# Causal masks in half-row matmuls and a new step order in an attention loop

## What was changed

The mask product of all 128 rows, two for each score unit (one for each half of the heads), becomes four of 64 rows: in the rows of each half first a product over the last 128 columns with the mask's rows of one half of the diagonal tile, then one over 64 columns with the other's. The stationary operand is a 64-row slice of a small table, half_id, and the masks are stored in the order that this wants; this adds constants that GpSimd makes at the start. The attention loop gets a new list, and the last pass keeps the old one, without the steps of the next sequence.

```diff
@@ -58,7 +58,7 @@
 CB = CAP // P
 NBLOCK = TOKENS * TOPK // P + E
 BLANK = E * RB + 3 * TOPK
-N_CONSTS, N_EARLY, N_IDENT = 24, 22, 4
+N_CONSTS, N_EARLY, N_IDENT = 34, 32, 3
 SKIP = 1 << 24
 EPS = 1e-5
 MAGIC = float(0x5F3759DF)
@@ -80,27 +80,39 @@
 
 
 ORDER = [
+    ("s1", 0, 0), ("rankC",), ("gate", 0), ("s1", 0, 1), ("s1", 0, 2), ("gate", 1), ("gth", 0), ("s1", 0, 3),
+    ("s1", 0, 4), ("copy", 0), ("copy", 1), ("up", 0), ("s1", 0, 5), ("gth", 1), ("negsplit", 0), ("s1", 1, 0),
+    ("up", 1), ("scat", 0), ("s1", 1, 1), ("negT", 0), ("copy", 2), ("scat", 1), ("lnA",), ("gate", 2), ("s1", 1, 2),
+    ("gth", 2), ("placeV",), ("s1", 1, 3), ("lnB",), ("gate", 3), ("up", 2), ("ent2",), ("s2", 0, 0), ("s2", 0, 1),
+    ("gth", 3), ("copy", 3), ("lnC",), ("up", 3), ("s2", 0, 2), ("s2", 0, 3), ("s1", 1, 4), ("xT", 0), ("xT", 1),
+    ("s1", 1, 5), ("xT", 2), ("xT", 3), ("s1", 2, 0), ("vr", 0), ("negsplit", 1), ("s1", 2, 1), ("s1", 2, 2),
+    ("scat", 2), ("qk", 0), ("s2", 0, 4), ("negT", 1), ("scat", 3), ("s1", 2, 3), ("s1", 2, 4), ("av", 0, 0),
+    ("s1", 2, 5), ("qk", 1), ("s2", 1, 0), ("s1", 3, 0), ("qk", 2), ("part0", 0), ("s2", 1, 1), ("negsplit", 2),
+    ("s2", 1, 2), ("av", 0, 1), ("av", 0, 2), ("part0", 1), ("s2", 1, 3), ("s1", 3, 1), ("vr", 1), ("negT", 2),
+    ("s1", 3, 2), ("s2", 1, 4), ("av", 0, 3), ("vr", 2), ("avT", 0), ("s1", 3, 3), ("s1", 3, 4), ("vr", 3),
+    ("s1", 3, 5), ("negsplit", 3), ("s2", 2, 0), ("av", 1, 0), ("s2", 2, 1), ("negT", 3), ("s2", 2, 2), ("av", 1, 1),
+    ("s2", 2, 3), ("av", 1, 2), ("av", 1, 3), ("s2", 2, 4), ("route",), ("avT", 1), ("qk", 3), ("s2", 3, 0),
+    ("rank",), ("s2", 3, 1), ("av", 2, 0), ("s2", 3, 2), ("av", 2, 1), ("s2", 3, 3), ("av", 2, 2), ("exps",),
+    ("rankA",), ("av", 2, 3), ("down", 0), ("s2", 3, 4), ("avT", 2), ("down", 1), ("av", 3, 0), ("av", 3, 1),
+    ("av", 3, 2), ("rankB",), ("av", 3, 3), ("down", 2), ("part0", 2), ("avT", 3), ("down", 3), ("stack", 0),
+    ("part0", 3), ("oproj", 0), ("stack", 1), ("oproj", 1),
+]
+
+LAST_ORDER = [
     ("rankC",), ("gate", 0), ("placeV",), ("copy", 0), ("scat", 0), ("s1", 0, 0), ("gth", 0), ("up", 0), ("s1", 0, 1),
-    ("copy", 1), ("scat", 1), ("s1", 0, 2), ("gate", 1), ("s1", 0, 3), ("s1", 0, 4), ("gth", 1), ("up", 1), ("lnA",),
+    ("copy", 1), ("scat", 1), ("s1", 0, 2), ("gate", 1), ("s1", 0, 3), ("s1", 0, 4), ("gth", 1), ("up", 1),
     ("gate", 2), ("s1", 0, 5), ("negsplit", 0), ("gth", 2), ("s1", 1, 0), ("up", 2), ("s1", 1, 1), ("copy", 2),
-    ("ent2",), ("negT", 0), ("scat", 2), ("copy", 3), ("scat", 3), ("gate", 3), ("lnB",), ("lnC",), ("gth", 3), ("up", 3), ("s2", 0, 0), ("s2", 0, 1), ("s2", 0, 2), ("s1", 1, 2), ("xT", 0),
-    ("xT", 1), ("xT", 2), ("s1", 1, 3), ("xT", 3), ("s1", 1, 4), ("s2", 0, 3), ("vr", 0), ("qk", 0), ("vr", 1),
-    ("s1", 1, 5), ("negsplit", 1), ("part0", 0), ("s2", 0, 4), ("qk", 1), ("negT", 1), ("s1", 2, 0),
-    ("s1", 2, 1), ("av", 0, 0), ("av", 0, 1), ("part0", 1), ("s1", 2, 2), ("s2", 1, 0), ("av", 0, 2), ("av", 0, 3),
-    ("s1", 2, 3), ("s1", 2, 4), ("s1", 2, 5), ("avT", 0), ("qk", 2), ("s2", 1, 1),
-    ("s2", 1, 2), ("negsplit", 2), ("s2", 1, 3), ("part0", 2), ("qk", 3), ("s2", 1, 4), ("negT", 2),
-    ("s1", 3, 0), ("s1", 3, 1), ("part0", 3), ("av", 1, 0), ("av", 1, 1), ("av", 1, 2),
-    ("av", 1, 3), ("s1", 3, 2), ("s2", 2, 0), ("s1", 3, 3), ("vr", 2), ("s1", 3, 4), ("s2", 2, 1),
-    ("avT", 1), ("s2", 2, 2), ("s2", 2, 3), ("vr", 3), ("s1", 3, 5), ("negsplit", 3), ("route",),
-    ("s2", 2, 4), ("negT", 3), ("av", 2, 0), ("av", 2, 1), ("av", 2, 2), ("av", 2, 3), ("s2", 3, 0),
-    ("s2", 3, 1), ("avT", 2), ("stack", 0), ("s2", 3, 2), ("s2", 3, 3), ("rank",), ("s2", 3, 4),
-    ("exps",), ("stack", 1), ("down", 0), ("down", 1), ("rankA",), ("av", 3, 0), ("av", 3, 1), ("av", 3, 2),
-    ("av", 3, 3), ("avT", 3), ("rankB",), ("down", 2), ("down", 3), ("oproj", 0), ("oproj", 1),
...
 ]
-
-
-def attention_steps(with_next):
-    return [s for s in ORDER if with_next or s[0] not in NEXT_STEPS]
 
 
 def last_steps(order):
...
@@ -227,6 +238,7 @@
         cos_t = in_gu([P, SEQ])
         sin_t = in_gu([P, SEQ])
         ident_r = sb("ident_r", [P, P], F32R)
+        half_id = sb("half_id", [P, 3 * HALF], BF16)
         mask_qk = sb("mask_qk", [P, P], BF16)
         mask_kq = sb("mask_kq", [P, P], BF16)
         before = sb("before", [P, P], BF16)
@@ -327,8 +339,7 @@
             return b * TIMES[name] + k + 1
 
         block = stack.enter_context(nc.Block())
-        body = attention_steps(True)
-        tail = last_steps(attention_steps(False))
+        body, tail = ORDER, last_steps(LAST_ORDER)
 
 
 
...
-            zeros_kept(NEG, 0, 1, -1)
-            const(pool.tensor_copy(mask_qk[:], tri_f[:]))
-            zeros_kept(NEG, 0, -1, 1)
-            const(pool.tensor_copy(mask_kq[:], tri_f[:]))
+            const(pool.memset(half_id[:], 0.0))
+            const(pool.memset(tri_f[:], 0.0))
+            for a in range(2):
+                const(pool.affine_select(out=tri_f[:, 0:HALF], in_=tri_f[:, 0:HALF], compare_op=ALU.not_equal, fill=1.0,
+                                         base=-HALF * a, pattern=[[-1, HALF]], channel_multiplier=1))
+            const(pool.tensor_copy(half_id[:, HALF:2 * HALF], tri_f[:, 0:HALF]))
+            for a in range(2):
+                rows = slice(HALF * a, HALF * (a + 1))
+                zeros_kept(NEG, -HALF * a, 1, -1)
+                const(pool.tensor_copy(mask_qk[rows, :], tri_f[rows, :]))
+                zeros_kept(NEG, HALF * a - HALF, -1, 1)
+                const(pool.tensor_copy(mask_kq[rows, :], tri_f[rows, :]))
             zeros_kept(1.0, 0, 1, -1)
             const(pool.tensor_copy(before[:], tri_f[:]))
             assert made[0] == N_EARLY
@@ -969,11 +987,13 @@
                         rows, h = slice(HALF * a, HALF * a + KROWS), 2 * g + k0 + k
                         nc.tensor.matmul(ps[:, a, k * n:(k + 1) * n], q_st[rows, h, i * P:(i + 1) * P],
                                          k_st[rows, h, 0:n], start=(k == 0), stop=False, skip_group_check=True)
-                for a in range(2):
-                    dst = ps[:, a, 0:nk * n].rearrange("p (k n) -> p k n", n=n)[:, :, n - P:n]
-                    ins = nc.tensor.matmul(dst, identb[:],
-                                           mask_qk[:].rearrange("p (o n) -> p o n", o=1).broadcast_to([P, nk, P]),
-                                           start=False, stop=True, skip_group_check=True)
+                for r in range(2):
+                    for a in range(2):
+                        rows, m = slice(HALF * a, HALF * (a + 1)), P - HALF * r
+                        dst = ps[:, a, 0:nk * n].rearrange("p (k n) -> p k n", n=n)[:, :, n - m:n]
+                        ins = nc.tensor.matmul(dst, half_id[rows, HALF - HALF * r:3 * HALF - HALF * r],
+                                               mask_qk[rows, 0:m].rearrange("p (o n) -> p o n", o=1).broadcast_to([HALF, nk, m]),
+                                               start=False, stop=(r == 1), skip_group_check=True)
                 ins.then_inc(pe["s1"], 1)
 
             def negT(b, step, env):
@@ -1000,16 +1020,20 @@
                         rows = slice(HALF * a, HALF * a + MROWS)
                         nc.tensor.matmul(ps[:, a, lo:lo + n], k_st[rows, h, kt * P:(kt + 1) * P],
                                          q_st[rows, h, kt * P:SEQ], start=(lo == 0), stop=False, skip_group_check=True)
-                for a in range(2):
-                    if u < 2:
-                        dst, rhs = ps[:, a, 0:P], mask_kq[:]
-                    else:
-                        if u < 4:
-                            dst = ps[:, a, :].rearrange("p (k n) -> p k n", n=P)[:, 0:NT:3, :]
+                for r in range(2):
+                    for a in range(2):
+                        rows, m = slice(HALF * a, HALF * (a + 1)), HALF * (r + 1)
+                        rhs = mask_kq[rows, P - m:P]
+                        if u < 2:
+                            dst = ps[:, a, 0:m]
                         else:
-                            dst = ps[:, a, :].rearrange("p (k n) -> p k n", n=2 * P)[:, :, 0:P]
-                        rhs = mask_kq[:].rearrange("p (o n) -> p o n", o=1).broadcast_to([P, 2, P])
-                    ins = nc.tensor.matmul(dst, identb[:], rhs, start=False, stop=True, skip_group_check=True)
+                            if u < 4:
+                                dst = ps[:, a, :].rearrange("p (k n) -> p k n", n=P)[:, 0:NT:3, 0:m]
+                            else:
+                                dst = ps[:, a, :].rearrange("p (k n) -> p k n", n=2 * P)[:, :, 0:m]
+                            rhs = rhs.rearrange("p (o n) -> p o n", o=1).broadcast_to([HALF, 2, m])
+                        ins = nc.tensor.matmul(dst, half_id[rows, HALF - HALF * r:3 * HALF - HALF * r], rhs,
+                                               start=False, stop=(r == 1), skip_group_check=True)
```

(24 more changed lines are left out.)

## The program it belongs to

```python
xn = layernorm(x)                                  # x: 16 x 512 x 256, f32
q, k, v = xn @ Wq.T, xn @ Wk.T, xn @ Wv.T          # 16 heads of 16
q, k = rope(q, k)
scores = where(causal, -inf, q @ k.T * 16 ** -0.5) # 512 x 512 per head
attn = softmax(scores) @ v @ Wo.T
top4 = top_k(softmax(xn @ router_w.T + router_bias), 4)   # of 32 experts, renormed
moe = sum over top4 of weight * down_e(silu(gate_e(xn)) * up_e(xn))
shared = (silu(xn @ sgate_w.T) * (xn @ sup_w.T)) @ sdown_w.T
out = x + attn + moe + shared
```

## The kernel as it stood

| | before |
|---|---|
| time, median (three runs) | 2210.15 us |
| profiled execution: time, span | 2212.25 us, 2210.4 us |
| busy over the span: TensorE, VectorE, ScalarE, GpSimd | 83%, 63%, 36%, 32% |
| busy from 724 to 828 us: TensorE, VectorE, ScalarE, GpSimd | 91.28, 66.27, 39.47, 32.53 us |
| granted TensorE clock in that window | 0.90 |
| mask products of s1 (line 974) | 768, 127.1 us busy, mean 249 ns |
| VectorE's row maxima (line 723) | 384, 392.7 us busy, mean 1044 ns |

### Profiler output for the unedited kernel

One profiled execution on the slowest core, in us unless ns is written; L12 is line 12 of the kernel. 1 busy time (PEld: TensorE's weight loads), 2 busy tenths in 40 slices (PEclk: granted clock), 3 DMA queues, 4 the chain that ended last, 5 costly groups with the idle time before them and its releaser, 6 DMA issues. The chain is left out here.

```text
span 2210.4 us, 40408 instructions
## 1 busy us (share of the span) xinstructions
PE 1840.5 (83%) x10417; PEld 1113.6 (50%) x10418; DVE 1387.2 (63%) x3462; ACT 803.0 (36%) x1667; POOL 705.7 (32%) x704
## 2 busy tenths in 40 slices
PE   5898899988989889898888989879699999999400
PEld 2354454545545444454444545444487878878300
DVE  5666567675676666667666676653466656656487
ACT  2333333343333434333343333423244444444200
POOL 5312213232131321314223142220255555555300
PEclk8998899999999899999999999887799999999755
DMA  6160633606335062451624516168455555555399
GB/s 136 50 111 23 118 45 80 105 20 124 42 83 100 25 122 32 95 90 35 119 31 99 89 36 117 24 146 230 139 169 170 171 157 171 165 156 170 106 346 329
DMA packets 171114, 253.03 MB, mean 114 GB/s; under 512 B 24757, under 2 KB 120894, under 8 KB 171072
## 3 DMA queue, kind: packets, MB, share of 16 engines
q1 hardware_dynamic: 123136, 164.14, 35.3%
q0 software_dynamic: 26112, 67.42, 8.5%
q10 hardware_dynamic: 21824, 20.98, 3.1%
HBM read 112.54 MB, written 92.70 MB: 93 GB/s over the span
## 5 line engine op out<-in xcount | busy, mean ns | idle before, releaser
L723 DVE TENSOR_REDUCE neg<-ps_u 128x2 f32<-128x768 f32 (+3 forms) x384 | 392.7, 1044 | 233.3 <-PE ps_u L974 146.6
L508 POOL DMA_INDIRECT values<-we_gu,slot x256 | 248.4, 970 | 741.2 <-ACT we_gu L580 533.9
L1237 POOL DMA_INDIRECT y_dram<-yb_all,xg x288 | 283.0, 983 | 236.7 <-issue 166.1
L1001 PE MATMUL ps_u<-q_st,k_st 50*128 50x512 f32 (+3 forms) x1024 | 172.2, 396 | 103.0 <-DVE neg L723 42.7
L954 PE MATMUL ps_g<-we_gu 128*128 128x512 f32 x512 | 246.3, 613 | 0.6
L970 PE MATMUL ps_u<-k_st,q_st 48*128 48x128 f32 (+3 forms) x1024 | 188.4, 406 | 49.9 <-DVE neg L723 24.6
L600 ACT ACTIVATE probs<-ps_u 128x1024 f32<-128x1024 f32 x160 | 159.3, 1021 | 156.9 <-PE ps_u L1012 156.6
L600 ACT ACTIVATE we_d<-ps_u 128x1024 f32<-128x1024 f32 x160 | 160.3, 1021 | 142.6 <-PE ps_u L1012 130.4
L970 PEld LDWEIGHTS ps_u<-k_st,q_st 48*128 48x128 f32 x1024 | 89.4, 191 | 187.5 <-issue 96.8
L1001 PEld LDWEIGHTS ps_u<-q_st,k_st 50*128 50x128 f32 x1024 | 89.6, 202 | 183.9 <-DVE neg L723 59.9
L1289 PE MATMUL ps_u<-we_d,h_t 128*128 x576 | 174.8, 385 | 0.0
(11 more groups left out here) (171 smaller groups left out, 2938.3 us busy)
## 6 DMA issues: line engine op xcount, KB each, us to landing
xg<-values SPq DMA_DIRECT2D x288, 129.0 KB
ys<-y_dram SPq DMA_DIRECT2D x64, 512.0 KB, 5.4
q_st<-we_gu SPq DMA_DIRECT2D x192, 128.0 KB, 4.3
k_st<-we_gu SPq DMA_DIRECT2D x192, 128.0 KB, 6.8
we_gu<-x SPq DMA_DIRECT2D x16, 512.0 KB
xres<-x SPq DMA_DIRECT2D x16, 512.0 KB
sum_dram<-osum SPq DMA_DIRECT2D x16, 512.0 KB
we_gu<-wgu_e ACTq DMA_DIRECT2D x16, 512.0 KB, 5.5
```

What stands on the lines that cost most here:

```text
L508: pool.indirect_dma_start(values[:, :], bass.IndirectOffsetOnAxis(ap=slot[:, k:k + 1], axis=0), xs[:, t % 2, j, :], None).then_inc(scatter ...
L723: nc.vector.tensor_reduce(neg[:, g % 2, i, :, k0:k0 + nk], ps[:, :, 0:nk * n].rearrange("p a (k n) -> p a k n", n=n), AX.X, ALU.max, negat ...
L1001: nc.tensor.matmul(ps[:, a, lo:lo + n], k_st[rows, h, kt * P:(kt + 1) * P], q_st[rows, h, kt * P:SEQ], start=(lo == 0), stop=False, skip_g ...
L1237: pool.indirect_dma_start(y_dram[:, :], bass.IndirectOffsetOnAxis(ap=ent[k][:, 0:1], axis=0), yb[k][:, :], None, bounds_check=TOKENS * TOP ...
```

## Expected

The prediction took TensorE to bound the attention loop's fifteen passes; -4 us from stops, -0.5 from slow stretches and -1 from masks made -5.5 us a pass, 83 us in all, so 2127 us, range 2065 to 2195 us.

## Timing with the edit

New time over old: 0.9597, so faster.

The kernel takes 2123.04 us after the change (median; 2113.64 to 2124.67), against 2210.32 us before on the same chip: a ratio of 0.9597, 95% interval 0.9579 to 0.9614. The profiled execution took 2111.95 us, a little less than any of the timed ones; one more execution took 2134.01 us.

A forecast was written before the change was run, and what follows sets the result against it.

The forecast's parts named there:

- TensorE's stops: Ahead of the second score products in the attention loop: two thirds of 6.1 us a pass go, -4 us a pass.
- the 3 us more a pass that the prediction feared: Early in each pass TensorE waits for in-order VectorE; with no mask saving, 2255 us; chance of slower 0.13.
- The half clock behind stops: Mask pairs behind stops take 0.61 us, otherwise 0.39; fewer slow stretches give perhaps -0.5 us a pass.
- The masks: Score units' mask products: fewer columns as side-by-side halves save 1.9 us, extra instructions take back perhaps half: -1 us a pass.
- The sum: Over fifteen passes of the attention loop: -5.5 us a pass, 83 us in all, so about 2127 us.

## Review

### Why the time came out as predicted, and where the terms differ

The main cause of the measured 4.0% is the new order of steps. With it alone, and the masks left as they were, the kernel took 2128.60 us against 2195.85 us for the kernel before on the same chip, a ratio of 0.9691 (0.9625 to 0.9758): three quarters of the gain, with the order counted first. The new masks are worth 0.9597 / 0.9691 = 0.990 on top of it (0.982 to 0.999 by the ends of the two intervals), and by themselves, in the old order, they made the kernel 1.2% slower.

**TensorE's stops, 4 us a pass expected from the order.** Right: with the order alone the stops went from 9.9 to 6.0 us a pass, 3.9 us less. The waits for the maxima on their way through the transposing product and the DMA (15.0 and 20.2 us in fourteen passes) went to nothing; that they did so because more steps now lie between is how the lists read. Waits of score units for VectorE fell from 53.0 to 28.5 us in fourteen passes, so the 3 us more a pass that the prediction feared from its ordered work did not come; those for ScalarE rose from 23.4 to 55.3, 43.8 of them a new one of 3.1 us in every pass.

**The half clock behind stops, 0.5 us a pass expected.** Seen with the order alone, and lost again with the masks. The time at half clock was 11.95 us a pass before, 9.75 with the order alone and 11.46 after the whole change, each from one execution; what the order alone took from the passes beyond the stops, 0.9 us with the same products, fits this. The granted clock of whole executions, on the chip where the order alone ran, points the same way: 0.89 to 0.909 before, 0.906 to 0.92 with the order alone. In the kernel before the clock fell at 725.4 us, about 1 us after a stop of 2.29 us had ended (at 724.44), and in the kernel after at 706.1 us, just behind the stop of 3.92 us.

**The masks, 1 us a pass expected.** The net fits, 88.51 to 87.55 us a pass between the order alone and the whole change in one execution of each, but the reasoning missed its two halves. TensorE's steps fell by some 4 us at a like clock, not 1, and 3.1 us of that stood in the trace, since 1.7 us more of each pass ran at half clock. The fewer columns are 1 to 1.4 us of it, by a kernel that ran the masks of 64 rows over as many columns as before. The other 3 us or so come from the rows: a mask of 64 rows saves the changes from 64 rows to 128 and back between two score units: 0.65 us for such a unit with masks of 128 rows, 0.43 us with halves of the same columns. Ahead of a projection it saves nothing, 0.66 us with either, and the projection then takes 1.91 us for 1.82. The Trainium skill's page "TensorEngine Tiling (Array Packing)", section "Key Properties", says that changing the tiling mode drains TensorE; these two pairs of numbers agree. And 2.2 us of the 3.1 came back as stops; the units are emptied no faster than before: VectorE's 384 reductions took 391.6 us after and 392.7 us before. The same page, under "PSUM Bottleneck", says that tiling speeds up TensorE and not the emptying of PSUM; the 2.2 us here and the 5.2 us below agree.

**The terms were added as if independent.** They are not. In the old order the same masks took 3.6 us from what a pass takes beside its stops and gave 5.2 us of stops back, so a pass grew from 93.28 to 94.86 us. Where the mask products were left out altogether, the old order kept 4.5 us a pass of 8.0 saved (ratio 0.9607), the new one 7.7 of 10.0 (0.9111). In these two orders a cut in TensorE's work paid more where fewer stops stood to begin with (6.0 us a pass for 9.9). Why the 64-row masks lose more than they save in the old order, while no masks at all still gain there, is not settled: the waits for VectorE's maxima rose from 53.0 to 88.1 us in fourteen passes with the masks alone and were 49.2 us (25.4 + 23.8) without any, and no run separates the single stops. The half clock does not tell the two apart: 16.09 us a pass with the masks alone, 16.58 without any.

**The sum.** Expected were 15 passes of 5.5 us, 83 us; measured were 87.3 us by the medians. That it came so close is partly luck: between the kernels before and after the stops fell by 1.7 us a pass and not 4, TensorE's steps by 4.0 and not 1, and the half clock by next to nothing. In the profiled executions, 100 us apart, fourteen passes of 5.7 us gave 80 us, and the first pass ended 15 us earlier, which the prediction had not told apart from the others (with the order alone it ended 14 us earlier, so this too is the order). The stops that remain are not one misplaced step: with the copy of the second rotated chunk moved behind two exponentials, the 3.9 us stop of each pass vanished, but waits for VectorE's maxima rose from 34.3 to 64.3 us in fourteen passes and the time at half clock from 11.46 to 16.34 us a pass, and the ratio stayed at 0.960.

### What to carry to other kernels

When several score or accumulation units share two PSUM buffers, look first at the waits for what empties them, and put other products between the units and more distance between a reduction and its use; that was worth 3.1% here without any change in the work. Value a cut in the products themselves only by a run in the order that will be kept: the same 64-row masks cost 1.2% in the old order and gained 1.0% (0.1 to 1.8%) in the new. Before you read a difference between two traces as work, look at the granted clock of the same stretch: passes of one kernel took 85.06 us at 0.98 and 89.60 us at 0.90. Keep products with the same split of TensorE's rows next to each other; here that saved steps, and whether it saved time hung on the order. What it saves shows between starts of neighbours, not in the mean length of one.

### What was not expected of the hardware

The change of row layout costs about 0.1 us at each crossing: from a score product of 512 columns to its mask 0.43 us passed with 128 rows (702.84 to 703.27) and 0.34 us with 64 (707.96 to 708.30), and from the mask's start to the next score product 0.22 and 0.09 us at the same columns. With the mask of 64 rows the crossing is only moved where a projection follows, and from the start of the projection to the next product 1.91 us then pass, for 1.82.

The time that the same steps take beside their stops goes with the granted clock: in the kernel after, 76.3 us in the passes at 0.98 and 81.5 to 82.1 us in those at 0.90. Fewer stops did not always mean less half clock: with the copy moved, stops of 6.57 us a pass stood beside 16.34 us at half clock, for 8.16 and 11.46 without the move. What decides it no run here shows.

Taking work or a wait out of the way brought up other waits each time: with the faster masks, with the earlier exponential, and, in part, with the masks left out. VectorE was busy for 843.75 of 1225.73 us in the fourteen passes after, about 69%, and still ended many of TensorE's waits: its share of busy time does not tell that it is late at the units.
